# Running counts moved from VectorE to TensorE and ScalarE, with two-slot buffers

## The diff under test

In the running passes the accumulation leaves VectorE. ScalarE makes `KI`, the identity scaled by the step's keep factor, four per slot; PE adds `KI^T @ ACC[j-1]` to a step's counts in the same PSUM group as a third product; ScalarE copies the sum to `ACC[j]`. One-hots and `KI` have buffers of two slots. PE makes the next slot's edge terms between the second and third count. The two scans of 432 elements become one of 864, and the reset copy of ScalarE doubles from 128x384 to 128x768. In the attention pass VectorE no longer takes the logits of slot u+1 ahead of the states of slot u, and ScalarE copies and stores the rows of slot u-1 ahead of the exponentials of slot u.

```diff
...
     STAGE = BUF[:, 3 * T:3 * T + 2 * 5 * CH].rearrange("p (s a k) -> p s a k", s=2, a=5)
     EA = BUF[:, 2 * T:2 * T + 4 * P].rearrange("p (s a m) -> p s a m", s=2, a=2)
     ring0 = 2 * T + 4 * P
-    RHS = BUF[:, ring0:ring0 + CS * CW].bitcast(BF16).rearrange("p (j a c) -> p j a c", j=CS, a=2)
-    LO = BUF[:, ring0 + CS * CW:ring0 + CS * (CW + P)].bitcast(BF16).rearrange("p (j a c) -> p j a c", j=CS, a=2)
-    ring1 = ring0 + CS * (CW + P)
-    ACC = BUF[:, ring1:ring1 + CS * CW // 2].bitcast(BF16).rearrange("p (j c) -> p j c", j=CS)
+    RHS = BUF[:, ring0:ring0 + 2 * CS * CW].bitcast(BF16).rearrange("p (j a c) -> p j a c", j=2 * CS, a=2)
+    LO = BUF[:, ring0 + 2 * CS * CW:ring0 + 2 * CS * (CW + P)].bitcast(BF16).rearrange("p (j a c) -> p j a c", j=2 * CS, a=2)
+    ring1 = ring0 + 2 * CS * (CW + P)
+    KI = BUF[:, ring1:ring1 + CS * P].bitcast(BF16).rearrange("p (j c) -> p j c", j=2 * CS)
+    ACC = BUF[:, ring1 + CS * P:ring1 + CS * P + CS * CW // 2].bitcast(BF16).rearrange("p (j c) -> p j c", j=CS)
+    assert ring1 + CS * P + CS * CW // 2 <= 6 * T
     CNT16 = BUF[:, :].bitcast(BF16).rearrange("p (r c) -> p r c", r=3)
     CNT = BUF[:, 0:BLOCK]
     NOUGHT = BUF[:, BLOCK:BLOCK + 3 * DIM]
...
     max_flat = [STG[:, 0:DIM * K9], XTQ[:, 0:DIM * K9]]
     scales_flat = psX[:, 0:SW * K9]
     scales = scales_flat.rearrange("p (c k) -> p c k", k=K9)
-    reset_flat = psX[:, 0:DIM // 2 * K9]
+    reset_flat = psX[:, 0:DIM * K9]
     reset_cols = reset_flat.rearrange("p (c k) -> p c k", k=K9)
     most_all = sb("most_all", [P, 1])
     most_row = sb("most_row", [1, 1])
...
     OUTG = psO[:, 0:GB * OUT_COLS].rearrange("p (j c) -> p j c", c=OUT_COLS)
     ETERM = psO[:, :].rearrange("p (s b c) -> p s b c", s=2, b=2)
     psM = [psA, psB, psX]
-    step_sums = [psA[:, 0:CW], psB[:, 0:CW], psX[:, 512:512 + CW]]
     STEP_PS = psO[:, :].rearrange("p (a k) -> p a k", a=4)[:, :, 0:CH]
 
     inputs_loaded = sem("inputs_loaded")
...
 
             m = MAX_PASSES.index(q)
             pe.wait_ge(out_used, out_group_base({1: MAX1, 2: MAX2}[q], "carry") + 1)
-            for u in range(SLOTS):
+            def terms_of(u):
                 s = u % 2
                 pe.wait_ge(ea_loaded[s], 16 * (m * ITERS + u // 2 + 1))
                 pe.wait_ge(eterm_used, m * SLOTS + u + 1)
...
                     mm = pe.matmul(ETERM[:, s, a, 0:4 * DIM], EA[:, s, a, :], WE[:, m, :, :].rearrange("k c d -> k (c d)"),
                                    start=True, stop=True)
                 mm.then_inc(eterm_ready[s], 1)
-                for j in range(CS):
-                    k = m * HALF + u * CS + j
-                    sums = step_sums[k % 3]
-                    pe.wait_ge(onehot_ready, k + 1)
-                    if k >= 3:
-                        pe.wait_ge(acc_ready, k)
-                    pe.matmul(sums, LO[:, j, 0, :], RHS[:, j, 0, :], start=True, stop=False)
-                    pe.matmul(sums, LO[:, j, 1, :], RHS[:, j, 1, :], start=False, stop=True).then_inc(counted, 1)
+
+            def count(u, j):
+                k, h = m * HALF + u * CS + j, u % 2 * CS + j
+                sums = psM[j % 2][:, 0:CW]
+                pe.wait_ge(onehot_ready, k + 1)
+                pe.wait_ge(acc_ready, k + 1)
+                pe.matmul(sums, LO[:, h, 0, :], RHS[:, h, 0, :], start=True, stop=False)
+                pe.matmul(sums, LO[:, h, 1, :], RHS[:, h, 1, :], start=False, stop=False)
+                pe.wait_ge(keep_ready, m * SLOTS + u + 1)
+                pe.wait_ge(acc_ready, k + 2)
+                pe.matmul(sums, KI[:, h, :], ACC[:, (j - 1) % CS, :], start=False, stop=True).then_inc(counted, 1)
+
+            terms_of(0)
+            for u in range(SLOTS):
+                count(u, 0)
+                count(u, 1)
+                if u + 1 < SLOTS:
+                    terms_of(u + 1)
+                count(u, 2)
+                count(u, 3)
             pe.wait_ge(acc_ready, (m + 1) * HALF + 2)
 
         def sum_by_counts(n, exact16):
...
             if f in (MAX1, MAX2, MEAN1, MEAN2):
                 root_rows(f, NG - 1)
 
+        def keeps(m, u):
+
+            if u >= 2:
+                act.wait_ge(counted, m * HALF + (u - 1) * CS + 1)
+            for j in range(CS):
+                keep = nc.scalar.activation(KI[:, u % 2 * CS + j, :], ident[:, :], ACT.Copy,
+                                            scale=STEP[:, 4, u * CS + j:u * CS + j + 1])
+            keep.then_inc(keep_ready, 1)
+
+        def take_counts(m, u, j):
+            act.wait_ge(flushed[j], 16 * (m * SLOTS + u + 1))
+            act.wait_ge(counted, m * HALF + u * CS + j + 2)
+            nc.scalar.copy(ACC[:, j, :], psM[j % 2][:, 0:CW]).then_inc(acc_ready, 1)
+
         def attention_pass():
 
             stored_rows = hist0.rearrange("(p t) w -> p t w", p=P)
...
             for u in range(SLOTS):
                 if u:
                     act.wait_ge(scanned, u)
+                    rows_back(u - 1)
+                    store(u - 1)
                 act.wait_ge(exp_in, u + 1)
                 nc.scalar.activation(EX[:, u % 2, 0, :, :], EX[:, u % 2, 0, :, :], ACT.Exp).then_inc(scales_made, 1)
                 nc.scalar.activation(weights, EX[:, u % 2, 1, :, :], ACT.Exp).then_inc(exp_done, 1)
-                if u + 2 < SLOTS:
-                    head_resets(u + 2)
                 act.wait_ge(scales_made, u + 1)
                 nc.scalar.copy(scales[:, :, 1:K9].rearrange("p (h w) k -> p h w k", w=HW),
                                EX[:, u % 2, 0, :, 1:K9].unsqueeze(2).broadcast_to([P, HEADS, HW, S])).then_inc(scales_ready, 1)
-                if u:
-                    rows_back(u - 1)
-                    store(u - 1)
+                if u + 2 < SLOTS:
+                    head_resets(u + 2)
                 c = (u - 2 - COLUMNS_SLOT) // 3
                 if (u - 2 - COLUMNS_SLOT) % 3 == 0 and c in range(CHUNKS):
                     act.wait_ge(stage_ready, c + 1)
...
             store(SLOTS - 1)
 
         def running_pass(f, q):
+            m = MAX_PASSES.index(q)
+
             stored_rows = hist.rearrange("(p t) w -> p t w", p=P)
 
             def column_resets(u):
                 nc.scalar.copy(reset_cols[:, :, 1:K9],
-                               reset[:, u * S:(u + 1) * S].unsqueeze(1).broadcast_to([P, DIM // 2, S])).then_inc(resets_ready, 1)
+                               reset[:, u * S:(u + 1) * S].unsqueeze(1).broadcast_to([P, DIM, S])).then_inc(resets_ready, 1)
 
             def rows_back(u):
                 nc.scalar.copy(ROWSW[:, u % RING, :, :],
...
 
             act.wait_ge(out_ready, out_group_base(f, "rows") + NG)
             act.wait_ge(pass_begun, q + 1)
+            act.wait_ge(steps_loaded, 32 * (m + 1))
+            act.wait_ge(counted, m * HALF + 1)
+            keeps(m, 0)
             for u in range(SLOTS):
                 if u:
+                    take_counts(m, u, 0)
                     act.wait_ge(scanned, q * SLOTS + u)
                 column_resets(u)
+                take_counts(m, u, 1 if u else 0)
                 if u:
                     rows_back(u - 1)
                     store(u - 1)
+                else:
+                    take_counts(m, u, 1)
+                take_counts(m, u, 2)
+                if u + 1 < SLOTS:
+                    keeps(m, u + 1)
+                take_counts(m, u, 3)
             act.wait_ge(scanned, (q + 1) * SLOTS)
             rows_back(SLOTS - 1)
             store(SLOTS - 1)
...
             link(nc.vector.memset(scales[:, :, 0:1], 0.0))
             link(nc.vector.memset(state_cols[1][:, :, S:K9], 0.0))
             dve.sem_inc(pass_begun, 1)
-            logits(0)
             for u in range(SLOTS):
-                if u + 1 < SLOTS:
-                    logits(u + 1)
+                logits(u)
                 states(u)
                 if u < 2 * TABLE_ITERS:
                     table_piece(u)
...
             link(nc.vector.memset(max_cols[1][:, :, S:K9], 0.0))
             dve.sem_inc(pass_begun, 1)
             dve.wait_ge(steps_loaded, 32 * (m + 1))
-
-            def one_hots(n):
-                j = n % CS
-                for a in range(2):
-                    ts(LO[:, j, a, :], iota16[:, 0:P], STEP[:, 2 + a, n:n + 1], None, ALU.is_equal)
-                    hot = ts(RHS[:, j, a, :], iota16[:, :], STEP[:, a, n:n + 1], None, ALU.is_equal)
-                hot.then_inc(onehot_ready, 1)
-
-            def accumulate(n):
-                j, k = n % CS, m * HALF + n
-                dve.wait_ge(flushed[j], 16 * (k // CS + 1))
-                dve.wait_ge(counted, k + 2)
-                dve.wait_ge(acc_ready, k + 2)
-                stt(ACC[:, j, :], ACC[:, (j - 1) % CS, :], STEP[:, 4, n:n + 1], step_sums[k % 3], ALU.mult, ALU.add).then_inc(acc_ready, 1)
-
             for u in range(SLOTS):
                 i, s = u // 2, u % 2
                 r, b = u % RING, u % 2
+                dve.wait_ge(counted, m * HALF + max(u - 1, 0) * CS + 1)
```

(19 more changed lines are left out.)

## The computation

```python
e = leaky_relu(a_src[src] + a_dst[dst], 0.2)                  # attention, 4 heads
m = segment_max(e, dst); e = exp(e - m[dst])
out = segment_sum(e / denom[dst] * h[src], dst)
...
msg = x[src] @ W_msg + edge_attr @ W_edge                     # twice: the maximum layers
agg = segment_max(msg, dst)
...
agg = segment_sum(h[src], dst) / max(cnt, 1)                  # the later layers: sums over edges
```

## Where the time went without the edit

| | before |
|---|---|
| median of 3 runs | 9664.12 us |
| profiled execution: time, span | 9668.98 us, 9667.1 us |
| DVE busy | 5488.2 us (57%) |
| POOL busy | 4854.0 us (50%) |
| PE busy | 4168.3 us (43%) |
| ACT busy | 1494.4 us (15%) |
| chain that ended last | DVE 42%, PE 17%, another core or an unknown queue 16%, issue 14%, POOL 9% |

### Its profile

One profiled execution on the slowest core, in us unless ns is written; L12 is line 12 of the kernel. 1 busy time (PEld: TensorE's weight loads), 2 busy tenths in 40 slices (PEclk: granted clock), 3 DMA queues, 4 the chain that ended last, 5 costly groups with the idle time before them and its releaser, 6 DMA issues.

```text
span 9667.1 us, 76664 instructions
## 1 busy us (share of the span) xinstructions
PE 4168.3 (43%) x19184; PEld 2477.7 (26%) x19184; DVE 5488.2 (57%) x13228; ACT 1494.4 (15%) x2140; POOL 4854.0 (50%) x5030
## 2 busy tenths in 40 slices
PE   1100000000344444444443444444444438999999
PEld 1000000000311111111111111111111118899999
DVE  4554444444466776677675667767766657522222
ACT  0122222222211111111111111111111110000000
POOL 6666666666255665556654555665655540000000
PEclk6555555555555555555555555555555558999999
DMA  4232222222133333333332333333333325667667
GB/s 130 72 84 77 74 75 78 76 78 75 26 104 102 105 104 102 102 103 104 102 104 70 105 102 105 105 102 104 106 101 103 102 78 201 215 236 260 233 235 250
DMA packets 642350, 1133.27 MB, mean 117 GB/s; under 512 B 164860, under 2 KB 422287, under 8 KB 641634
## 3 DMA queue, kind: packets, MB, share of 16 engines
q1 hardware_dynamic: 360256, 440.38, 14.6%
q0 software_dynamic: 159184, 251.10, 13.2%
q10 hardware_dynamic: 122578, 438.40, 11.4%
HBM read 716.67 MB, written 412.70 MB: 117 GB/s over the span
## 4 chain that ended last, share of the span: by engine, by line
DVE 42%; PE 17%; another core or an unknown queue 16%; issue 14%; POOL 9%; ACT 1%; DMA 1%; DVEq 0%; SPq 0%; POOLq 0%; ACTq 0%
DVE BUF L1498 8%; POOL CG L446 8%; DVE BUF L1490 7%; DVE BUF L1489 5%; PE psB L722 5%; PE psX L722 5%; PE psA L722 5%; DVE XTQ L1514 3%; DVE STG L1514 3%; DVE STG L1523 3%; DVE XTQ L1523 3%; DVE EX L1437 1%; PE psO L664 1%; DVE terms L1429 1%
## 5 line engine op out<-in xcount | busy, mean ns | idle before, releaser
L446 POOL DMA_INDIRECT CG<-table,BUF x4704 | 4514.6, 960 | 2952.5 <-issue 1375.5
L692 PE MATMUL psO<-WE,BUF 128*128 128x384 f32 x1568 | 1119.8, 869 | 183.8 <-DMA BUF<-in_edge_attr 146.9
L1490 DVE TENSOR_SCALAR BUF<-iota,EG 128x392 bf16<-128x392 f16 x3136 | 1024.8, 327 | 100.4 <-issue 99.8
L1489 DVE TENSOR_SCALAR BUF<-iota,EG 128x128 bf16<-128x128 f16 x3136 | 865.5, 276 | 51.3 <-issue 41.1
L952 ACT COPY psX<-BUF 128x384 f32<-128x384 f32 x392 | 189.0, 482 | 4268.7 <-DVE STG L1523 1807.4
L765 PE MATMUL psA<-ident,F 128*100 128x128 f32 x1 | 0.5, 452 | 1936.0 <-DVEq L1403 1936.0
L472 POOL CAST CG<-EG x35 | 27.8, 794 | 1351.6 <-DVEq L1173 1351.6
L1523 DVE TENSOR_TENSOR_SCAN STG<-psX,STG 128x432 f32<-128x432 f32 x392 | 392.6, 1043 | 470.9 <-remote 407.1
L1523 DVE TENSOR_TENSOR_SCAN XTQ<-psX,XTQ 128x432 f32<-128x432 f32 x392 | 392.8, 1043 | 454.0 <-remote 394.3
L692 PEld LDWEIGHTS psO<-WE,BUF 128*128 128x128 f32 x1568 | 481.8, 328 | 626.8 <-issue 317.8
L701 PE MATMUL psA<-BUF 128*128 128x392 bf16 x523 | 254.0, 486 | 858.5 <-remote 369.4
(11 more groups left out here) (276 smaller groups left out, 6636.2 us busy)
## 6 DMA issues: line engine op xcount, KB each, us to landing
BUF<-counts SPq DMA_DIRECT2D x245, 784.0 KB
BUF<-counts ACTq DMA_DIRECT2D x245, 784.0 KB
counts<-BUF SPq DMA_DIRECT2D x1572, 98.0 KB
hist<-CG ACTq DMA_DIRECT2D x392, 384.0 KB
hist<-CG ACTq DMA_DIRECT2D x196, 416.0 KB
CG<-table,BUF POOLq DMA_INDIRECT x4704
BUF<-in_edge_attr SPq DMA_DIRECT2D x392, 128.0 KB
table<-TB SPq DMA_DIRECT2D x14, 336.0 KB
```

The costliest lines, as they stand in the source:

```text
L446: pool.indirect_dma_start(out=rows_in[:, u % RING, k, :], out_offset=None, in_=tab, in_offset=bass.IndirectOffsetOnAxis(ap=SRC[:, u * S + ...
L692: mm = pe.matmul(ETERM[:, s, a, 0:4 * DIM], EA[:, s, a, :], WE[:, m, :, :].rearrange("k c d -> k (c d)"), start=True, stop=True)
L1489: ts(LO[:, j, a, :], iota16[:, 0:P], STEP[:, 2 + a, n:n + 1], None, ALU.is_equal)
L1490: hot = ts(RHS[:, j, a, :], iota16[:, :], STEP[:, a, n:n + 1], None, ALU.is_equal)
```

## Measured

New time over old: 1.0225, so slower.

The changed kernel takes 9879.53 us (median of 8 runs, 9860.39 to 9901.0); the kernel before, in the same comparison, 9662.9 us. The ratio is 1.0225, with a 95% interval of 1.0212 to 1.0238: it is slower by about 217 us. The profiled execution has a span of 9840.9 us.

A forecast was written before the change was run, and what follows sets the result against it. The forecast took VectorE's loop to bound the running passes at 12.8 us a slot; 11.2 us after the change saves 630 us, the attention pass about 120 us: 9664 - 750, about 8910 us, range 8450 to 9400 us.

The forecast's parts named there:

- VectorE's loop bounds the running passes.: Running passes: VectorE's some 9 us of work a slot plus remote waits, 2.0 us before scans and about 1 before accumulations, set the pace.
- The new loop's own length, estimated at 8.8 us a slot.: Running passes, PE and ScalarE: four counts at 1.2 us (4.8 us), 2.9 us of edge terms, and partly hidden ScalarE copies.
- Remote waits of 2 to 3 us a slot to move to PE and ScalarE.: Running passes: PE gets a third more products, so these waits move there, making 11.2 us a slot and saving 630 us.
- The edge terms.: Running passes: 2.9 us a slot of edge terms, in the middle of the serial loop of PE and ScalarE.
- The attention pass.: Attention pass: states stop waiting for the next slot's gather, stores leave earlier; 0.6 us a slot, about 120 us saved.
- The other side.: Running passes: serial-loop remote waits total 4.5 us, a slot 13.3 us, no attention gain, about 9860 us; chance of slower 0.12.

## Looking back

### Why the prediction was wrong

The forecast was 8910 us, 750 us faster; the measured time is 9879.53 us, 217 us slower.

**"VectorE's loop bounds the running passes."** This step failed first. It added VectorE's 9 us of work and 3 us of remote waits a slot (12 us, where 12.8 had been read), and took the waits for something that goes with VectorE's work. With the gathers of the running passes left out of the kernel before, VectorE's idle time ahead of its scans fell from 924.9 to 52.7 us and a slot from about 12.87 to 8.94 us. So the waits go with GpSimd's gathers. The trace of the kernel before shows what VectorE waited for: in 125 of 374 slots (2750 to 7700 us) its scan began over 2 us after its own add had ended, up to 8.3 us, and in 124 of them this wait ended with the semaphores of VectorE's own last copy and add; ScalarE's reset had been done for 8.8 us or more. Without gathers no scan was over 0.5 us late in this way. The pace is set by GpSimd's cycle: mostly 24 gathers, about 10.0 to 10.2 us a slot in every kernel with gathers, in which waits of the others are prolonged, then a pause until they have brought a row store out, 2.6 to 3.4 us a slot. Freed time on VectorE counts in that cycle only if the next row store comes sooner, and it came later: between 3000 and 5000 us the pauses took 3.08 us a slot instead of 2.86, and the gathers themselves 10.15 instead of 10.03.

The Trainium skill, in "Runtime: NRT & Kernel Launch", section "Instruction fetch mechanics", says that the sequencer fetches its next instructions by itself and that the cost of this is mostly hidden. The trace agrees for the kernel before without those gathers: its same 13228 VectorE and 19184 PE instructions run with 52.7 us of idle time ahead of the scans. Beside the gathers it is the signal that is late: of the 265 late copies of counts told of below, 223 began within 0.2 us of a recorded update of the semaphore that tells of a count.

**The new loop's own length, estimated at 8.8 us a slot.** This was near: the changed kernel without those gathers takes 8.58 us a slot, and is 142 us faster than the kernel before without them (8000.07 against 8142.55 us). The relief of VectorE is real; it shows only where nothing gathers beside it.

**"Remote waits of 2 to 3 us a slot to move to PE and ScalarE."** This term was mis-sized, and it decided the sign. Gathers lengthen the changed kernel's slot from 8.58 to 13.35 us, by 4.8 us; the kernel before by 3.9 us. The forecast treated the waits as a toll per engine. They hang on single signals: a PE product ended at 4007.68 us and ScalarE's copy of it began at 4018.24 us, 10.6 us later, where without gathers such a copy began 0.10 us after its product. In the running passes of the changed kernel (2750 to 7700 us) 265 of 1445 copies of counts began over 2 us after both their product and ScalarE's work before had ended, 247 of them due during a burst of gathers; without gathers none began over 0.45 us late. The way back was not late: PE's third product began at most 0.14 us after the later of ScalarE's copy and PE's own work before it, in all 1445 cases. So not every handoff, a signal on which another engine waits, pays the toll.

**The edge terms.** The forecast counted them as 2.9 us of work in the middle and missed that moving them half a slot earlier shortens the lead of their load, which SyncE issues behind the four stores of the slot before. PE's idle time ahead of them went from 183.8 to 707.1 us. The gathers do not make this wait: without them it is 670.6 us in the changed kernel, against 142.4 us in the kernel before.

**The main cause.** Two parts of the change lengthen the way to the next row store, for which GpSimd waits, each at one to two per cent, and they nearly add up. One is the running sum: each count now waits for ScalarE's copy of the count before it, and that copy for a signal from PE that often comes late while GpSimd gathers. The other is the earlier place of the edge terms, where PE waits for their load. Against the kernel before, the change is 1.0225; with the accumulation back on VectorE 1.009; with the edge terms back ahead of their slot's counts 1.013; with both back 0.996. So the earlier edge terms cost 0.95 to 1.3 points, and the running sum through PE and ScalarE 1.35 to 1.7.

Of the latter, PE's wait for ScalarE's last copy is the core: with the edge terms back in place, feeding the third product from the one-hots without that wait (the running sum is left out) took the ratio from 1.013 to 0.9912, with the same number of products and copies. Since this return is never late by itself, the likely reading is that it puts the late signals of successive counts one behind the other, where without it PE runs ahead. This is argued, not shown alone: without the wait the late copies did not become fewer (311 over 2 us instead of 306), so what changed is what they hold up. Why the edge terms' wait costs a point beside the gathers, while the changed kernel without gathers has nearly the same wait and is faster, stays open too. Another order on ScalarE does not help: making its reset and row copies first halved VectorE's waits (1923.4 to 909.1 us) and made the kernel slower, 1.0289.

**The attention pass.** 120 us were forecast; 360 gathers in 500 us became 358, and the running passes began 16 us sooner in the changed kernel's trace (2671.5 instead of 2687.8 us). With this order and both parts above undone they began at 2684.0 us, so hardly any gain came. All that is left of the change when both parts are undone is worth 0.4%.

**The other side.** The forecast's own counter-case, a slot of 13.3 us and 9860 us because remote waits add up on the serial loop, is what was measured (13.35 us, 9879.53 us). Its size is right; its reason covers the running sum and not the edge terms, so the match is in part luck. It was given 12 chances in 100. A row that shows waits whose releaser the trace can't name, on several engines, is a reason to give more.

### What to carry to other kernels

While GpSimd issues gathers back to back, count the signals that stand one behind the other on the way to what GpSimd waits for, not busy time alone: here an accumulation that stayed on VectorE (0.996 of the time before) beat one that crosses to ScalarE and back to PE (1.013), and the same crossing without its serial wait beat both (0.9912). Before work is moved, look at whether the waits of an engine vanish in stretches where GpSimd pauses; if they do, they will not stay behind with the work that is taken away. An earlier place for a consumer is only a gain if its load has lead to spare: check what the issuing queue has to do before that load, and time the kernel with only that place changed.

### What the hardware showed that was not expected

The gathers delay the start of other engines' instructions, not the instructions: ScalarE's copy of a count from the first bank takes 486 ns on average with gathers, with 2560.6 us of idle time ahead of these copies, and 485 ns without them, with 1368.6 us. The DMA share was 0.36 between 4000 and 5000 us of the changed kernel, so the DMA engines were on average not full.

Whose signal it is matters. In the running passes signals of PE and VectorE came late during bursts: in the changed kernel PE's counts reached ScalarE up to 14 us late, and in the kernel before VectorE waited up to 8.3 us for its own copy and add. Those of ScalarE to PE did not, though 1111 of 1445 fell into bursts of the changed kernel: in all of them PE's third product began at most 0.14 us after the ScalarE copy that it waits for and PE's own work before it had ended. SyncE is slowed even where the profile shows nothing that it waits for: one register move ahead of a store of counts takes 29 ns at the median, but up to 1404 ns in the kernel before; without the gathers none of these moves takes over 38 ns.

The Trainium skill, in "SBUF — State Buffer", section "SBUF: two separate sides", says that among the engines' ports to SBUF only the pair that VectorE and GpSimd share can make one wait for another. The trace agrees as far as ScalarE's durations go, by the 486 and 485 ns. The late counts are another matter: ScalarE got a count from PE 10.6 us late during a burst of gathers, a wait ahead of the copy and not in it. What in a gather delays the signals, the writing of its descriptors or its packets, was not tried and stays open.
